# The first row's q and k projection with the contraction outermost, behind three products of zeros

## The diff under test

The first row's q and k get their own function, `project_qk_first`. It sums all four chunks at once, in the eight PSUM banks of `pas`, `psc`, `pret` and `acc` (which become pairs of neighbours for this), with the slice `k` outermost and, in the first three slices, the high-high, low-high and high-low products each behind a wait of its own. The gates of the first row, and all its rotations, come behind it. On VectorE the three remainders of the later weights come ahead of the four rotations, and all four gates are finished behind them. Ahead of everything TensorE does three fp32 products of the cleared `state`.

```diff
+WARM = 3
...
-        pas = [pb(f"pas{i}", [P, 512]) for i in range(2)]
-        psc = [pb(f"psc{i}", [P, NC, P]) for i in range(2)]
-        pret = [pb(f"pret{i}", [P, 512]) for i in range(2)]
+        pas_b, psc_b, pret_b = pb("pas", [P, 2, 512]), pb("psc", [P, 2, NC, P]), pb("pret", [P, 2, 512])
+        pas, pret = [pas_b[:, i, :] for i in range(2)], [pret_b[:, i, :] for i in range(2)]
+        psc = [psc_b[:, i, :, :] for i in range(2)]
+
+        qk_first = [pas_b[:, :, :], psc_b[:, :, :, :].rearrange("p a c q -> p a (c q)"), pret_b[:, :, :], acc[:, :, :]]
...
+            def project_qk_first():
+
+                def term(k, c, n, rows, cols, start, stop):
+                    return nc.tensor.matmul(qk_first[c][:, n, :], rows[:, k, c * P:(c + 1) * P],
+                                            cols[:, k, n * D:(n + 1) * D], start=start, stop=stop)
+
+                for k in range(NK - 1):
+                    for ready, rows, cols in ((first_hi, x_h, wqk_h), (first_xlo, x_l, wqk_h), (first_lo, x_h, wqk_l)):
+                        pe.wait_ge(ready, k + 1)
+                        for c in range(NC):
+                            for n in range(2):
+                                term(k, c, n, rows, cols, k == 0 and ready is first_hi, False)
+                for ready in (first_hi, first_xlo, first_lo):
+                    pe.wait_ge(ready, NK)
+                for c in range(NC):
+                    for n in range(2):
+                        term(NK - 1, c, n, x_h, wqk_h, False, False)
+                        term(NK - 1, c, n, x_l, wqk_h, False, False)
+                        last = term(NK - 1, c, n, x_h, wqk_l, False, True)
+                    last.then_inc(qk_done, 1)
+
             def project_qk(b, c):
-                first = isinstance(b, int) and b == 0 and c == 0
                 if c == 0:
-                    if not (isinstance(b, int) and b == 0):
-                        pe.wait_ge(s_read, (NC - 1) * b)
+                    pe.wait_ge(s_read, (NC - 1) * b)
                 else:
                     pe.wait_ge(qk_read, NC * b + c)
                 ts = slice(c * P, (c + 1) * P)
                 order = [(n, k) for n in range(2) for k in range(NK)]
                 for n, k in order if c else sorted(order, key=lambda x: x[1]):
-                    if first and n == 0:
-                        pe.wait_ge(first_hi, k + 1)
-                        pe.wait_ge(first_lo, k + 1)
-                        pe.wait_ge(first_xlo, k + 1)
-                    elif c == 0 and n == 0:
+                    if c == 0 and n == 0:
...
+                    pe.wait_ge(qk_read, 1)
...
-                        project_qk(b + 1, p)
+                        if ret:
+                            project_qk(b + 1, p)
+                        elif p == 0:
+                            project_qk_first()
...
+            pe.wait_ge(dve_link, 1)
+            for _ in range(WARM):
+                nc.tensor.matmul(pas[0], state[:, 0, 0, :],
+                                 state[:, 0, :, :].rearrange("p q n -> p (q n)"), start=True, stop=True)
...
-            def rotate(b, c):
+            def rotate(b, c, qk=acc[:, :, :]):
...
-                ps = acc[:, :, :].rearrange("p a (h d) -> p a h d", h=NH)
+                ps = qk.rearrange("p a (h d) -> p a h d", h=NH)
...
+                if not ret:
+                    for n in range(3):
+                        weight_lo(n)
+                    for c in range(NC):
+                        rotate(b + 1, c, qk_first[c])
                 for p in range(NP):
                     if ret and p:
                         mask_scores(b, 2 * p)
                         mask_scores(b, 2 * p + 1)
                         pair_variance(b, p - 1, link, st(p - 1))
-                    if proj:
+                    if proj and ret:
                         rotate(b + 1, p)
-                        if not ret and p < 3:
-                            weight_lo(p)
-                        if not ret and p >= 2:
-                            finish_gate(b + 1, p - 2, link)
...
-                    for p in range(1 if ret else 2, NP):
+                    for p in range(1 if ret else 0, NP):
```

## The program it belongs to

```python
def _msr_forward(x, wqkv, wg, wo, gn_weight, gn_bias):
    qkv = x @ wqkv.T
    q, k, v = ...                       # 8 heads of 64
    q, k = _xpos_rotary(q, k, s)        # the first 32 of each head's 64 are rotated
    scores = einsum('bhid,bhjd->bhij', q, k) * decay
    ret = einsum('bhij,bhjd->bhid', scores, v)
    ret = (ret - mean) / sqrt(var + EPS) * gn_weight + gn_bias
    g = x @ wg.T
    return g * tanh(softplus(g)) * y @ wo.T

x = _layernorm(x + retention(x))
x = _layernorm(x + cross_attention(x, ctx, mask))
x = _layernorm(x + feed_forward(x))
```

## Baseline

| what | before |
|---|---|
| time, median of 3 executions | 1493.79 us (1493.05 to 1494.45) |
| the profiled execution, and its span | 1496.31 us, 1494.5 us |
| busy share: TensorE, VectorE, ScalarE, GpSimd | 95%, 55%, 26%, 16% |
| chain that ended last: TensorE, VectorE | 53%, 2% |
| TensorE busy from 10 to 20 us, from 20 to 30, from 60 to 70 | 7.63, 9.46, 8.78 us |
| granted TensorE clock from 10 to 20 us, from 20 to 30 | 1.00, 0.83 |
| the 12 fp32 products of 128 columns of the chunk states, together | 3.24 us |
| VectorE's clearing of `state` ends | 2.51 us |
| high parts of slice 0 ready; of the third later weight | 6.72 us; 24.46 us |
| remainder of a later weight on VectorE | 2.28 us each |
| finishing one gate on VectorE (reciprocal, then combination) | 3.35 and 0.69 us |
| GpSimd's addition in the rotation, beside a weight remainder | 3.17, 3.26, 3.27 us |

### Its profile

How to read it: one execution, slowest core, us unless ns; L and a number is a source line. 1 busy time by engine, 2 the same in 40 slices (tenths; PEclk the granted TensorE clock), 3 DMA queues, 4 the chain that set the end, 5 groups by cost and what they waited for, 6 DMA issues and landing times.

```text
span 1494.5 us, 19710 instructions
## 1 busy us (share of the span) xinstructions
PE 1426.4 (95%) x7360; PEld 1169.8 (78%) x7360; DVE 823.7 (55%) x1512; ACT 395.8 (26%) x676; POOL 238.3 (16%) x199
## 2 busy tenths in 40 slices
PE   6999999999999998665999999999999999999998
PEld 5888888888888887453888888888888888888886
DVE  4778787878787877959225234333253342432513
ACT  4413131323232323213222222222222222222221
POOL 4130303030302021435201101001010010010200
PEclk9999999999999999665999999999999999999999
DMA  6000202020201012747000102002010020020000
GB/s 238 24 6 1 84 0 84 1 83 7 77 13 71 19 60 82 186 105 187 29 1 26 42 0 67 0 0 67 0 39 28 0 67 0 0 67 0 28 1 29
DMA packets 40637, 67.95 MB, mean 45 GB/s; under 512 B 9184, under 2 KB 9312, under 8 KB 40448
## 3 DMA queue, kind: packets, MB, share of 16 engines
q1 hardware_dynamic: 40608, 67.56, 14.3%
HBM read 51.82 MB, written 15.73 MB: 45 GB/s over the span
## 4 chain that ended last, share of the span: by engine, by line
PE 53%; DVE 2%; issue 1%; DMA 0%; SPq 0%; ACT 0%; POOL 0%; POOLq 0%; DVEq 0%
PE pup L1003 8%; PE pup L1004 8%; PE pup L1005 8%; PE pdn L1003 8%; PE pdn L1004 8%; PE pdn L1005 8%; PE pxa L1024 2%; PE pxa L1054 1%; PE pxa L1016 1%; DVE w_new L232 1%; PE pxa L1044 0%; PE pxa L1045 0%; DMA mask_s<-in_mask 0%; DVE x_tok L1277 0%; PE pxa L1032 0%
## 5 line engine op out<-in xcount | busy, mean ns | idle before, releaser
L1192 DVE TENSOR_TENSOR hid_l<-hid,hid_h 128x512 fp32r<-128x512 f32 x128 | 95.0, 742 | 448.1 <-ACT hid_h L1152 447.9
L1151 ACT ACTIVATE hid<-pup,bup_s 128x512 f32<-128x512 f32 x128 | 88.2, 689 | 524.9 <-PE pup L1005 524.9
L1003 PE MATMUL pdn<-wd_h,hid_h 128*128 128x512 f32 x512 | 206.2, 403 | 0.0
L1003 PE MATMUL pup<-x_h,w_h 128*128 128x512 f32 x512 | 203.3, 397 | 0.0
L1004 PE MATMUL pup<-x_h,w_l 128*128 128x512 f32 x512 | 202.9, 396 | 0.0
L1005 PE MATMUL pup<-x_l,w_h 128*128 128x512 f32 x512 | 202.5, 395 | 0.0
L1004 PE MATMUL pdn<-wd_h,hid_l 128*128 128x512 f32 x512 | 202.3, 395 | 0.0
L1005 PE MATMUL pdn<-wd_l,hid_h 128*128 128x512 f32 x512 | 202.2, 395 | 0.0
L387 PE MATMUL acc<-w_h,x_h 128*128 128x512 f32 x256 | 105.0, 410 | 13.3 <-POOL x_l L849 10.0
L740 DVE RECIPROCAL sc_T<-sc_T 128x512 f32<-128x512 f32 x32 | 107.1, 3347 | 16.1 <-ACT sc_T L627 16.1
L1003 PEld LDWEIGHTS pup<-x_h,w_h 128*128 128x128 f32 x512 | 96.9, 189 | 22.9
(11 more groups left out here) (161 smaller groups left out, 2463.2 us busy)
## 6 DMA issues: line engine op xcount, KB each, us to landing
x_tok<-in_x SPq DMA_DIRECT2D x8, 1024.0 KB, 5.2
out<-z_out SPq DMA_DIRECT2D x30, 256.0 KB, 2.1
x_raw<-in_xT SPq DMA_DIRECT2D x7, 1024.0 KB, 7.0
x_scratch<-x_tok SPq DMA_DIRECT2D x7, 1024.0 KB, 4.4
x_tok<-x_scratch SPq DMA_DIRECT2D x7, 1024.0 KB, 5.5
x_raw<-in_qup SPq DMA_DIRECT2D x16, 256.0 KB, 4.8
qk_tok<-in_sup SPq DMA_DIRECT2D x32, 128.0 KB, 5.3
x2b<-in_qdn SPq DMA_DIRECT2D x16, 256.0 KB, 4.8
```

The source lines that it names most:

```text
L1003: nc.tensor.matmul(dst, lh, rh, start=first, stop=False)
L1151: nc.scalar.activation(hid[:, f % 2, :], pup[f % 2][:, :], ACT.Relu, bias=bup_s[:, f:f + 1])
L1192: return nc.vector.tensor_tensor(dst, a, hi.bitcast(F32), ALU.subtract)
```

## On the chip

The kernel needs nearly the same time, 0.32% less.

| what | before | after |
|---|---|---|
| time, median of 7 executions each | 1494.29 us (1493.05 to 1494.58) | 1488.70 us (1487.67 to 1491.08) |
| the profiled execution, and its span | 1496.31 us, 1494.5 us | 1487.67 us, 1485.9 us |
| TensorE busy from 10 to 20 us, from 20 to 30, from 60 to 70 | 7.63, 9.46, 8.78 us | 10.00, 10.00, 8.83 us |
| granted TensorE clock from 20 to 30 us | 0.83 | 1.00 |
| busy share: TensorE, VectorE, ScalarE, GpSimd | 95%, 55%, 26%, 16% | 96%, 55%, 27%, 16% |

The ratio of the times is 0.9968, with a 95% interval of 0.9956 to 0.9979: that is 4.8 us, between 3.1 and 6.6. The profiled execution after is the fastest of its seven, and that of before lies above its seven, so the two spans (8.6 us apart) overstate the gain; the medians give 5.6.

A forecast was written before the change was run, and what follows sets the result against it. TensorE was taken to bound the kernel (53% of the chain of waits). Transposes at 44.7 instead of 52.17 gain 7.5 us, part is given back, and the remaining 6.5 us give 1487.2 us, range 1484.5 to 1491.0.

The forecast's parts named there:

- The products of q and k: TensorE before the loop: 96 products take 21.8 us, begin near 8, end near 30; gates and first v near 43.5.
- The transposes wait for the rotations: Ahead of the loop: four rotations of 4.46 us end near 44.6; TensorE idles about 1 us, transposes at 44.7, not 52.17.
- What is given back: Before the loop: gate finishes (16 us of VectorE) end near 58.5, state update holds TensorE about 1 us; 6.5 us remain.
- That the loop carries the lead to the end: Steady loop, forecast to start near 63 us: it carries the remaining 6.5 us to the end.
- The strongest way to the other side: GpSimd's additions in the rotations cost 3.2 us, not 1.30; loop about 1 us late, about 1497 us; chance of slower 0.03.
- The zeros: TensorE's start: from 2.51 us on, they take 3.24 us, or at half the clock twice that.

## Review

### Why the prediction was right

**The main cause.** The time was forecast at 1487.2 us, with 1484.5 to 1491.0 as the range, and came to 1488.7. The kernel became 5.6 us faster by its medians because TensorE no longer waits between 2.6 and 43 us: it does the 96 products of the first row's q and k without pausing for the last slices of x or for a bank to be read, and VectorE and GpSimd rotate the results in one chain with nothing beside it. TensorE is done with q, k, the gates and the first v at 43.3 us instead of 52.3; 1.7 us of this is a stretch at half pace that stood behind the wait for the bank (20.55 to 24.29 us) and went with it. The steady loop, in which a row's projection is mixed with the retention of the row before, starts at 62.15 us instead of 69.45.

Undoing single parts shows the shares at the loop. With the chunk outermost again, and the slice inside, it starts at 65.78 (3.6 us lost) and the kernel takes 1491.63 us; with the weight remainders between the rotations at 68.01 (5.9 us lost, 1.6 of them by another stretch at half pace) and 1493.33 us; without the zeros at 62.37 (0.2 us, which later weights account for) and 1489.55 us. In the first two of these executions the later weights (of the gates, the output and v) came 1 us later than in the trace of the changed kernel; against a changed kernel with weights as late, an estimate from another execution (below), the losses are 2.7 and 4.9 us. The shares don't add up, since the transposes wait for the later of two chains, TensorE's products and the rotations.

**The products of q and k: right.** The forecast let them begin near 8 us and end near 30, and gates and first v near 43.5. They began at 7.07, the gates followed at 29.53, and the first v's last product started at 42.90.

**The transposes wait for the rotations: right.** The forecast took 4.46 us for a rotation, four in a chain behind the last weight remainder at 26.8, and transposes at 44.7 after about 1 us of idle time. The chain started at 26.25, a rotation took 4.6 us (26.25, 30.90, 35.45, 40.01), and the transposes came at 44.51 after 1.22 us.

**What is given back: too large.** VectorE finishes the four gates (a reciprocal and a combination each) only behind the rotations; the forecast had this end near 58.5 and hold TensorE for 1 us. It ended at 57.9, and TensorE waited 0.40 us. The lead at the loop was 7.3 us in the trace, against 6.5 forecast.

**That the loop carries the lead to the end: right in kind.** From the first store of a finished row on, eight profiled executions, with and without the change, took 1343.4 to 1345.7 us, with a mean of 1344.3 on either side. But the medians show 5.6 us (the interval is 3.1 to 6.6), not 7.3. The forecast missed that the lead isn't the same in all executions, for two reasons. First, the chain of rotations now hangs on the arrival of the later weights. In the profiled execution the gate weight's high part began at 16.67 us; in four experiments made from the changed kernel at 17.64 to 17.68. Two of these equal the changed kernel up to extra products that stand right ahead of the loop. In the one with 38 of them, the rotations and the last chunk state were late by the same 1 us; with that, a lead of 6.3 us is what such an execution has. Second, the longer wait for the rotations can be followed by half pace. In the one with 22 extra products TensorE waited 1.90 us and then needed 1.6 us more for the same work; the scores ahead of the loop came 2.2 us later than in the first trace, which leaves a lead of 5.1. The 5.6 us lie between these leads. How often each kind occurs in the timed executions, of either kernel, can't be told from eight traces, so this account of the difference between 7.3 and 5.6 is not shown, and a loss behind the first store isn't excluded.

That 1487.2 came within 1.5 us of the result is in part luck: the lead in the trace was 0.8 us larger than forecast, 1.7 us of it don't appear in the medians, and the two misses partly cancel.

**The strongest way to the other side: a true mechanism, not met here.** It was that GpSimd's additions cost 3.2 us in place of 1.30. They cost 1.29 because the remainders precede the rotations. Put between them, they made three of the four additions 3.2 us, the wait for the rotations 3.65 us with half pace behind it, and brought the kernel back to 1493.33 us.

**The zeros: no part of the gain.** The forecast gave them none, and without them the kernel took 1489.55 us, with an interval that overlaps that of the change. They take 2.57 to 7.07 us, end after slice 0's high parts are there (6.33 us), and what they spare, 3.5 us at half pace, would otherwise have been spent doing a part of the real products.

### What to carry to other kernels

While operands arrive slice by slice, the order of a contraction decides whether TensorE waits: with a bank for every output tile, taking the slice outermost gives each arriving slice several times the work (24 products here instead of 6). Then look for what the next consumer waits for, and draw up its chain with the engine order around it; here moving three subtractions on VectorE in front of that chain was worth more at the loop (5.9 us, with the other changes in place) than the new order of the contraction (3.6) or the zeros. Products of zeros ahead of the real work brought nothing here, because the real work could start at half pace meanwhile and the next wait was set by another engine. And where a chain hangs on the arrival of data, one trace gives one lead: here leads of 7.3, 6.3 and 5.1 us stood behind the same code.

### What the hardware showed that was not expected

GpSimd's addition of 128x512 took 3.16 to 3.27 us when a VectorE subtraction of two operands in SBUF ran beside it, and 1.29 us when a reciprocal did (42.04 us after the change, beside the reciprocal from 41.88). With the weight remainders put between the rotations, the first such subtraction ran from 26.96 to 29.24 and the addition from 27.21 to 30.37, so only 1.13 us of it lay behind the subtraction; that it stood still before that fits, but is not shown. The Trainium skill, page "SBUF — State Buffer", section "Who interferes with whom", says that a VectorE instruction with two inputs in SBUF contends with a GpSimd instruction that reads SBUF, and that one with at most one such input, outside VectorE's two-port modes, does not; these rows agree.

TensorE's pace could fall after a wait had ended: in the kernel before with the zeros put ahead, products began at full pace at 20.82 us behind 2.15 us of idle time, turned to half pace at 21.62 (0.43 us apart instead of 0.23) and kept it until 25.03; the granted clock of 20 to 30 us was 0.83. In the kernel before, the fall came with the first products behind the wait (20.55 us). The length of the wait alone doesn't tell whether the pace falls: over the first 70 us of the eight traces it fell behind waits of 1.90, 2.15 (twice) and 3.65 us, and not behind waits of 1.91, 2.14, 2.22 and 2.29 us. At the start of an execution the column of the granted clock can't be used: without the zeros the first products ran at half pace until 10.14 us, while it gives 1.00 for 0 to 10 us, and in the kernel before they did so until 13.74 us, while it gives 1.00 for 10 to 20. The Trainium skill, page "TensorE: Matmul & The Clock Gate", section "What's actually happening", says that the slower level is what an idle TensorE has by default and that activity releases it; the half pace of the first products agrees.
